# Rows of x by twelve 16-bit products: x cut into three pieces, node numbers loaded to four partitions

### What is the reference?

```python
# L0, four layers
agg = segment_sum(x[src], dst, N)
h = (1.0 + eps[i]) * x + agg          # then two linear layers with batch norms
# L1, once; row = src, col = dst
messages = x[col] @ W_T.T + W_T_b + (edge_attr_64 @ T_w.T + T_b)
aggregated = segment_sum(messages, row, N)
# L2, four layers; ea = silu(edge_attr_16 @ We + be)
agg = segment_sum(relu(x[src] + ea), dst, N)
h = silu((x + agg) @ W1[l] + b1[l]) @ W2[l] + b2[l]
# L3: attention over the edges, no pass of the kind changed here
```

### Which lines change?

x is cut into three bf16 pieces at the start of each pass: ScalarE rounds a quarter of x to bf16 (high), VectorE subtracts it (rest), ScalarE rounds the rest (middle), VectorE subtracts again (low). The three pieces sum to x exactly. The one-hots are written as bf16, and each of the four products becomes three, accumulated in the same PSUM place. The pieces and rests use the space of `HT` and `AC`, so VectorE's first write of `AC` now waits for the last row product. The node numbers are loaded to partitions 0, 32, 64 and 96 alone, and a VectorE `stream_shuffle` on 32-bit words copies each to the other 31 partitions of its quarter, once for every four groups.

```diff
+        x_pieces = part_of_big([P, 3, NODES_PAD // 2], HT * NODES_PAD).bitcast(BF16)
+        x_rest = part_of_big([P, 2, NODES_PAD // PARTS])
...
+        big16 = big[:, :].bitcast(BF16)
+        hots_t = onehot[:, :, :].bitcast(BF16)[:, :, 0:GSLOTS]
...
+        def x_part(k):
+            return big[0:NT, NA * NODES_PAD + k * (NODES_PAD // PARTS):NA * NODES_PAD + (k + 1) * (NODES_PAD // PARTS)]
+
+        def piece(which, k):
+            return x_pieces[0:NT, which, k * (NODES_PAD // PARTS):(k + 1) * (NODES_PAD // PARTS)]
...
 # TensorE
                         for j in range(UNIT):
                             c = slice(j * P, (j + 1) * P)
-                            ins = pe.matmul(ps[:, r, c], onehot[0:NT, r, c], big[0:NT, ds(at_[q] + NA * NODES_PAD, D)],
-                                            start=True, stop=True)
+                            for k in range(3):
+                                ins = pe.matmul(ps[:, r, c], hots_t[0:NT, r, c],
+                                                big16[0:NT, ds(at_[q] + (2 * HT + k) * NODES_PAD, D)],
+                                                start=k == 0, stop=k == 2)
                         ins.then_inc(rows_mm, 1)
+                pe.wait_ge(high_cut, PARTS * (n["edges"] + 1))
+                pe.wait_ge(middle_cut, PARTS * (n["edges"] + 1))
+                pe.wait_ge(low_cut, PARTS * (n["edges"] + 1))
                 laps(pe, TRIPS, rows_of)
...
 # ScalarE
-                    act.dma_start(row_b[:, k, :],
+                    act.dma_start(row_b[0:P:32, k, :],
                                   node_bytes[w][ds(i * (2 * Q * GSLOTS) + k * RING * GSLOTS, RING * GSLOTS)]
-                                  .partition_broadcast(P)).then_inc(row_in[k], 16)
+                                  .partition_broadcast(P // 32)).then_inc(row_in[k], 16)
...
+                cut_before = PARTS * n["edges"]
+                for k in range(PARTS + 1):
+                    if k < PARTS:
+                        act.activation(piece(0, k), x_part(k), ACT.Copy).then_inc(high_cut, 1)
+                    if k:
+                        act.wait_ge(rest_made, cut_before + k)
+                        act.activation(piece(1, k - 1), x_rest[0:NT, (k - 1) % 2, :], ACT.Copy).then_inc(middle_cut, 1)
                 laps(act, TRIPS // 2, keep_rows)
...
 # VectorE
+                def spread(k):
+                    words = row_b[:, k, :].bitcast(I32)
+                    dve.stream_shuffle(words, words, [0] * 32).then_inc(row_spread, 1)
...
-                            dve.tensor_scalar(onehot[0:NT, r, :].rearrange("p (j u) -> p j u", u=P),
-                                              row_b[0:NT, (h * Q + q) // RING, q % RING * GSLOTS:(q % RING + 1) * GSLOTS]
+                            more = q % RING == 1 and not (last and k == SETS - 1)
+                            if more:
+                                row_here(i + (k + 1) // SETS, (k + 1) % SETS)
+                            dve.tensor_scalar(hots_t[0:NT, r, :].rearrange("p (j u) -> p j u", u=P),
+                                              row_b[0:NT, k, q % RING * GSLOTS:(q % RING + 1) * GSLOTS]
                                               .rearrange("p (u j) -> p j u", j=UNIT), part[0:NT, 0:1], None,
                                               ALU.is_equal).then_inc(row_hot, 1)
+                            if more:
+                                spread((k + 1) % SETS)
+
+                cut_before = PARTS * n["edges"]
+                for k in range(PARTS + 1):
+                    if k < PARTS:
+                        dve.wait_ge(high_cut, cut_before + k + 1)
+                        if k >= 2:
+                            dve.wait_ge(low_cut, cut_before + k - 1)
+                        dve.tensor_tensor(x_rest[0:NT, k % 2, :], x_part(k), piece(0, k), ALU.subtract).then_inc(rest_made, 1)
+                    if k:
+                        dve.wait_ge(middle_cut, cut_before + k)
+                        dve.tensor_tensor(piece(2, k - 1), x_rest[0:NT, (k - 1) % 2, :], piece(1, k - 1), ALU.subtract)\
+                           .then_inc(low_cut, 1)
+                row_here(0, 0)
+                spread(0)
                 laps(dve, TRIPS // 2, row_hots)
+                dve.wait_ge(rows_mm, base + GROUPS)
...
-                dve.wait_ge(rows_mm, base + GROUPS)
```

More of the change, by code:

```diff
@@ L64 @@
 MAGIC = 12582912.0
+PARTS = 4
+assert NODES_PAD % (2 * PARTS) == 0
 BLK = 2 * NT
@@ L378, in program @@
         ea_r = part_of_big([P, Q, MSG_W], HT * NODES_PAD)
+        x_pieces = part_of_big([P, 3, NODES_PAD // 2], HT * NODES_PAD).bitcast(BF16)
+        x_rest = part_of_big([P, 2, NODES_PAD // PARTS])
+        assert at[0] <= NA * NODES_PAD
+        big16 = big[:, :].bitcast(BF16)
+        hots_t = onehot[:, :, :].bitcast(BF16)[:, :, 0:GSLOTS]
         kv_r = part_of_big([P, RING, PER, 2 * D], NA * NODES_PAD)
@@ L409, in program @@
         row_hot, rows_mm, evicted = sem("row_hot"), sem("rows_mm"), sem("evicted")
+        row_spread = sem("row_spread")
+        high_cut, middle_cut, rest_made, low_cut = (sem(k) for k in ("high_cut", "middle_cut", "rest_made", "low_cut"))
         onehot_ready, seg_done, seg_added = sem("onehot_ready"), sem("seg_done"), sem("seg_added")
@@ L1265, in setup @@
                 dve.memset(big[0:NT, NA * NODES_PAD + NTILES * D:(NA + 1) * NODES_PAD], 0.0)
+                dve.memset(row_b[:, :, :].rearrange("p a b -> p (a b)")[:, GROUPS * 8:].bitcast(I32), 0)
                 dve.memset(pair_blank[:, :, 0], -1)
@@ L1424, in edges, with row_here @@
                 ring = unit_ring(way)
+                SETS = 2 * Q // RING
+                def row_here(i, k):
+                    dve.wait_ge(row_in[k], 16 * (n["edges"] * (TRIPS // 2) + i + 1))
+                def spread(k):
+                    words = row_b[:, k, :].bitcast(I32)
+                    dve.stream_shuffle(words, words, [0] * 32).then_inc(row_spread, 1)
                 def row_hots(i, first, last):
@@ L1428, in row_hots @@
                         for q in range(Q):
+                            k = (h * Q + q) // RING
                             if q % RING == 0:
-                                dve.wait_ge(row_in[(h * Q + q) // RING], 16 * (n["edges"] * (TRIPS // 2) + i + 1))
+                                dve.wait_ge(row_spread, n["edges"] * (GROUPS // RING) + i * SETS + k + 1)
                             g, r = i * (2 * Q) + h * Q + q, q % RING
```

### What did one profiled run look like?

The page is one execution under the profiler, slowest core; times in us unless marked ns, Lnnn a source line. Parts: engine busy times, 40 slices in busy tenths (PEclk is TensorE's granted clock), DMA queues, the critical chain, the costliest instruction groups (busy, mean ns, idle before and its releaser), DMA issues.

```text
span 10774.1 us, 217805 instructions
## 1 busy us (share of the span) xinstructions
PE 8040.4 (75%) x56538; PEld 7164.2 (66%) x56539; DVE 6746.2 (63%) x15646; ACT 3738.2 (35%) x7526; POOL 4968.2 (46%) x4705
## 2 busy tenths in 40 slices
PE   4699970677867967966499897888887976677763
PEld 3466650666866956965499886786876965666663
DVE  5577760355546546546656459769588597666665
ACT  0122210410611601602450254554644644444443
POOL 0777777146045055054015307237055073777772
PEclk7555555889989989988699999999999998888886
DMA  8776669797795894999197499799797995666665
GB/s 337 196 214 213 211 175 19 236 230 170 269 205 156 305 189 136 332 248 315 58 336 227 144 345 365 253 352 366 254 356 273 336 361 184 164 162 162 164 156 67
DMA packets 1848093, 2488.89 MB, mean 231 GB/s; under 512 B 662883, under 2 KB 1053893, under 8 KB 1847561
## 3 DMA queue, kind: packets, MB, share of 16 engines
q1 hardware_dynamic: 1327532, 1311.82, 41.8%
q0 software_dynamic: 301504, 974.53, 29.7%
q10 hardware_dynamic: 218909, 200.87, 6.8%
HBM read 1602.64 MB, written 991.98 MB: 241 GB/s over the span
## 4 chain that ended last, share of the span: by engine, by line
PE 23%; DVE 7%; POOL 7%; issue 6%; ACT 4%; DMA 3%; DVEq 1%; ACTq 0%; POOLq 0%; SPq 0%
PE ps L811 12%; PE ps L827 8%; POOL big L723 6%; DVE gath L1459 3%; ACT gath L1076 3%; PE ps L831 2%; DMA big<-kv_table,src_at 2%; ACT big L1212 1%; DMA big<-rec 1%; DVE heads L1535 0%; DVE gath L1531 0%; DVE gath L1547 0%; PE ps L952 0%; DVE big L1720 0%; DVE stats L1675 0%
## 5 line engine op out<-in xcount | busy, mean ns | idle before, releaser
L713 POOL DMA_INDIRECT gath<-msg_units,unit_at_d x2176 | 2322.4, 1067 | 3654.1 <-DMA msg_units<-gath 2703.0
L827 PE MATMUL ps<-onehot,gath 128*128 128x125 f32 x17408 | 2509.4, 293 | 869.4 <-ACT gath L1076 350.9
L827 PEld LDWEIGHTS ps<-onehot,gath 128*128 128x128 f32 x17408 | 2183.2, 199 | 1195.6 <-issue 788.2
L811 PE MATMUL ps<-big,onehot 125*128 x19584 | 2252.1, 277 | 462.9 <-DVE onehot L1434 426.2
L811 PEld LDWEIGHTS ps<-big,onehot 125*128 125x128 f32 x19584 | 2221.3, 193 | 496.4 <-issue 494.1
L1434 DVE TENSOR_SCALAR onehot<-row_b,part 125x512 f32<-125x512 uint8 x2448 | 1187.4, 486 | 1131.1 <-PE ps L811 1082.5
L1057 ACT ACTIVATE gath<-ps 128x512 f32<-128x512 f32 x2176 | 1299.3, 597 | 1167.3 <-PE ps L811 1165.6
L1452 DVE TENSOR_TENSOR onehot<-iota,node_d 128x500 f32<-128x500 f32 x2176 | 1462.4, 672 | 174.1 <-PE ps L827 111.5
L723 POOL DMA_INDIRECT big<-kv_table,src_at x1088 | 1089.3, 1001 | 528.6 <-issue 298.5
L1466 DVE TENSOR_TENSOR big<-big,ps 128x125 f32 x2448 | 684.1, 279 | 841.7 <-PE ps L827 677.6
L683 POOL DMA_INDIRECT rec<-big,idx_ring x832 | 969.9, 1166 | 280.4 <-issue 240.5
(11 more groups left out here) (209 smaller groups left out, 9450.2 us busy)
## 6 DMA issues: line engine op xcount, KB each, us to landing
msg_units<-gath SPq DMA_DIRECT2D x2176, 256.0 KB, 4.7
big<-ea_units SPq DMA_DIRECT2D x1088, 256.0 KB, 4.9
row_b<-node_row_s ACTq DMA_DIRECT2D x544, 256.0 KB, 5.1
ea_units<-rec SPq DMA_DIRECT2D x16, 4352.0 KB, 54.6
att_units<-big SPq DMA_DIRECT2D x272, 256.0 KB, 5.4
big<-rec SPq DMA_DIRECT2D x272, 256.0 KB, 3.8
big<-in_attr_t SPq DMA_DIRECT2D x208, 256.0 KB
rec<-big SPq DMA_DIRECT2D x1, 42640.0 KB, 152.3
```

Of the source, the lines that this page charges most:

```text
L713: pool.indirect_dma_start(ring[:, q, :], None, units, bass.IndirectOffsetOnAxis(ap=unit_at[w][:, g:g + 1], axis=0)).then_inc(gathered[q], 16)
L811: ins = pe.matmul(ps[:, r, c], onehot[0:NT, r, c], big[0:NT, ds(at_[q] + NA * NODES_PAD, D)], start=True, stop=True)
L827: ins = pe.matmul(ps[:, RING + r, 0:NT], ring[:, q, j, 0:D], hots[:, r, j, :], start=j == 0, stop=j == UNIT - 1)
```

### How fast was the old version?

| | before |
| --- | --- |
| median of three runs | 10818.31 us |
| span of the profiled execution, its own time | 10774.1 us |
| PE (TensorE products) busy | 8040.4 us, 75% |
| DVE (VectorE) busy | 6746.2 us, 63% |
| POOL (GpSimd) busy | 4968.2 us, 46% |
| ACT (ScalarE) busy | 3738.2 us, 35% |
| row products, line 811 | 19584 records, 2252.1 us busy |
| row one-hots, line 1434 | 2448, 1187.4 us busy |
| node numbers, `row_b` load | 544, 256 KB each |

### What was expected?

TensorE was taken to bound the nine first phases, with the transfers close behind at 0.735 us a group after the change. 10818 - 450 + 153 + 15 = 10536 us; predicted 10550 us, 10440 to 10760 us 8 times in 10.

### Did it help?

Run time went down by 0.95%.

The changed kernel takes 10711.9 us (median of four runs, 10707.03 to 10733.68), the kernel before 10818.19 us: ratio 0.9905, 95% interval [0.9891, 0.9918]. That is 106 us faster; 268 us were forecast. The time lies in the predicted range, but the gain is less than half of what the sum gave.

What follows compares the result with a forecast made beforehand.

Steps and rivals of the forecast that it cites:

- the sum: Whole kernel: 10818 us less 450 us in nine first phases, plus 153 us and 15 us of added work, 10536 us.
- Three 16-bit passes replace four, about 58 ns each.: TensorE's products in the first phases: 12 records a group, 0.69 us in place of 0.92 us, if weight loads stay hidden.
- The phase then goes at 0.735 us a group, 200 us, set by the transfers.: Nine first phases: 256 KB of stores a group at 365 GB/s take 0.72 us; taken as 0.735 us, 450 us saved.
- Cutting x into three pieces adds about 17 us a phase, 153 us.: Start of each first phase: subtractions, ScalarE's first copy, one spread and waits delay the first product about 17 us, 153 us in all.
- Moving the copy of x behind the products adds 15 us.: After the products of the first phases: the copy of x mostly hides under the wait for the last store; 15 us added.
- The strongest way to slower: 92 ns for a 16-bit product, as in the scatter stage: First phases' products: twelve at 92 ns make 1.10 us a group, 300 us a phase, 11420 us in all; slower overall 0.18.

### Why was the prediction wrong: the price of the products was right, the turn of TensorE's loop was not in the sum?

The kernel got 106 us faster, not 268 us, because the shorter products no longer cover the turn of TensorE's own loop. That turn (a branch and a load of eight tile numbers into registers) takes TensorE's sequencer, which also issues the products, 1.7 us in the median in both kernels. While it lasts, the array lives on the products already issued, about 16: at 112 ns each they last 1.88 us, at 56 ns about 0.9 us. So a hole of about 1.1 us opened after every eight groups, 33 times a phase, in nine phases. With the tile numbers loaded once a phase (which leaves out the choice of the right tile) the kernel took 0.971 of the time of before and the nine phases 1802.7 us, 200 us each, against 0.990 and 2031.2 us for the change: 25 us a phase, 228 us in nine, hang on the load and the address operations. With one address for the three products of a place in place of three the nine phases took 51 us less, so the address operations are worth about 6 us of these 25 us and the load about 20 us.

**Point by point.**

- *Three 16-bit passes replace four, about 58 ns each.* Right: the step from product to product is 56 ns, with a weight load for each. A group takes the array 12 x 56 = 0.67 us where it took 8 x 112 = 0.90 us. The Trainium skill, page "TensorE: Matmul & The Clock Gate", section "Wait — 56ns, not 53.3ns?", gives 55.6 ns from start to start for back-to-back products of 128 columns at the full clock; the trace has 56 ns, here with a weight load before each.
- *The phase then goes at 0.735 us a group, 200 us, set by the transfers.* This is the step that failed. It measured 0.83 us a group, 226 us. As a floor the figure was good: with the holes gone the phase took 0.73 us a group at 363 GB/s. But the sum took the rate of the slowest of products, eviction and transfers as the phase's rate; the turn of TensorE's loop, hidden while TensorE was busy all of its time, stood in it at nothing. It left a hole of about 1.1 us in every lap. The saving in nine phases was 259 us and not 450 us.
- *Cutting x into three pieces adds about 17 us a phase, 153 us.* Right: the start of a phase went from 0.85 us to 17.7 us, 151 us over the nine.
- *Moving the copy of x behind the products adds 15 us.* Too much by all of it: from the end of a first phase to the first product of the second one the nine passes take 155.1 us together, before the change 154.5 us.
- *The strongest way to slower: 92 ns for a 16-bit product, as in the scatter stage, an early stage with short 16-bit products.* It did not come. That stage ran where the granted clock was 0.53 to 0.58; in the steady work of the first phases it is 1.00, and the step is 56 ns for 128 columns.

With the measured terms the sum is 10818 - 259 + 151 = 10710 us; the kernel took 10712 us. That the two agree to 2 us is luck in part: the rest of the kernel varied by 66 us from trace to trace.

**What the two halves are worth.** The smaller loads of node numbers with the old products made the kernel 0.6% faster; the new products and the cut with the old loads made it 0.9% slower; both together made it 0.95% faster. The prediction put no price on the first half beyond freeing the DMA for the second. The first half worked by itself in the same place as the hole: it shortened the sequencer's load from a median of 1.19 us (up to 1.82 us) to 0.79 us, and the pauses between products, most of which followed the long loads, fell from 10.2 us to 2.0 us in a phase.

**What was not the cause.** The waits in the profile put most of TensorE's idle time down to VectorE's one-hots. Leaving out the spreads, which freed VectorE for 50 us a phase, changed nothing (2029.6 us in nine phases against 2031.2 us). Making the loop longer, sixteen groups a lap, did not help either (the kernel took 0.9955 of the time of before, the nine phases 2078.6 us): the load of sixteen tile numbers took 2.45 us in place of 1.19 us, so the holes were half as many and twice as long, and after some of them the granted clock fell to 0.50, 157 us in nine phases against 43 us, which made that form the slower one. In the change itself the clock was not the cause: it is 1.00 in the stretches of steady work before and after, and 0.50 only at the starts of phases, 43 us in nine in both kernels.

**What stays open.** Why the load still takes 1.19 us after the change, with smaller transfers, but 0.79 us with the smaller transfers and the old products, is not shown; without the spreads it took 1.19 us too, and with one address 1.24 us, so neither of these is the reason. No form was tried that reads the right tile numbers without stopping the sequencer for more than 0.9 us. And what holds the phase at 0.73 us once the holes are gone was not taken apart: the DMA is at 0.97 there, but VectorE (0.48 us for a one-hot and a quarter of 0.73 us for a spread) is close to it as well.

### What carries over to other kernels?

An engine that is busy all the time can hide its sequencer's work; here the amount that it could hide was counted in products (16.8 steps before, 16.6 with one address), not in time. Before making instructions shorter, add up what the sequencer does at a loop turn (branch, register loads, address operations) and compare it with the number of products that it can be ahead times their new duration; here 16 x 56 ns against 1.7 us. In a profile, holes of about equal length at equal counts of instructions point to a loop turn, whatever semaphore the row names; the test is to take the load out of the turn, not only to speed up the engine that is named.

### What did the runs show of the hardware?

- In these traces TensorE's sequencer was at most about 16 products (with their weight loads 32 instructions) ahead of the array at a turn of its loop: 16.8 steps of 112 ns before, 16.6 steps of 56 ns with one address a group and with sixteen groups a lap. The Trainium skill, page "Advanced Engine Details and Errata", section "Engine Queue Depths", gives 64 for TensorE. The traces here differ, whether products alone or products and weight loads are counted. An estimate from the page's 64, taken as products, is 64 x 56 ns = 3.6 us of cover, and the turn would have stayed hidden.
- A load of eight tile numbers from SBUF into the sequencer's registers took 0.60 us at the least, 1.19 us in the median and up to 1.82 us in one phase of the kernel before; sixteen took 2.45 us.
- A register operation for an address took 46 ns in the kernel after, but the three of a group, each followed by a product, start 0.124 us apart, so three addresses a group cost the sequencer 0.25 us more than one.
- The granted clock stayed at 1.00 through laps with holes of about 1.1 us in the kernel after; with sixteen groups a lap and holes of about 1.8 to 2.5 us it was 0.50 after some of them, and a product then took 106 ns in place of 56 ns.
- VectorE's spread of 128 x 512 words (`stream_shuffle`) took 0.73 us.
